# Query tiles between two stages: plain rows in DRAM, tiles with a home across both stages, and a later slot for scaling the output weights

## The edit

The DRAM tensor of the queries has the shape (tile, copy, 128 rows, 512) instead of (tile, 4 groups of heads, 96 rows, 512); so a store writes 128 whole rows, and a load of four heads gathers three blocks of 32 rows. The attention's query tile and the ring of turned queries are allocated once for both stages. The first stage zeroes the tile's last 32 rows and loads the queries of the first tile into it at step 16. It no longer waits at its end for the query stores and the row stores; the attention waits for them where it loads or overwrites. The four scalings of the output weights move from ahead of slot 0 into the ends of GpSimd's slots 12 to 15.

```diff
-        QF, QP, QT = t.sb("QF", [P, D]), t.sb("QP", [P, 2, D], BF16), t.sb("QT", [P, GRP, DC, P], BF16)
+        QF, QP, QT = t.sb("QF", [P, D]), t.sb("QP", [P, 2, D], BF16), g.query_ring
...
                     for piece in range(3):
-                        sp.dma_start(q_scratch[m, :, piece * HD:(piece + 1) * HD, :],
-                                     QT[:, r].rearrange("p c r -> p (c r)")).then_inc(q_out[r], 16)
+                        sp.dma_start(q_scratch[m, piece], QT[:, r].rearrange("p c r -> p (c r)")).then_inc(g.q_out[r], 16)
...
+                if n == NT:
+                    sp.wait_ge(g.q_out[0], 48)
+                    for k in range(4):
+                        sp.dma_start(g.queries[0:3 * HD, 4 * k:4 * k + 4, :],
+                                     q_scratch[0, :, k * HD:(k + 1) * HD, :].rearrange("v d (h r) -> v d h r", h=4)
+                                     ).then_inc(g.queries_in[k], 16)
...
             sp.wait_ge(bp_in, 16)
-            for r in range(GRP):
-                sp.wait_ge(q_out[r], NT // GRP * 48)
             for i in range(TERNS):
                 sp.wait_ge(tern_out[i], SLICES // TERNS * 16)
-            sp.wait_ge(x_out, (NT - KEPT) * 16)
...
+SCALE_AT = HEADS - DC
...
             def load_queries(q, k):
 
-                if q:
-                    sp.wait_ge(scored, 2 * ((q - 1) * HEADS + 4 * k + 3) + 2)
+                sp.wait_ge(g.q_out[q % GRP], (q // GRP + 1) * 48)
+                sp.wait_ge(scored, 2 * ((q - 1) * HEADS + 4 * k + 3) + 2)
                 sp.dma_start(QT[0:3 * HD, 4 * k:4 * k + 4, :],
-                             q_scratch[q, k].rearrange("p (h r) -> p h r", h=4)).then_inc(qt_in[k], 16)
+                             q_scratch[q, :, k * HD:(k + 1) * HD, :].rearrange("v d (h r) -> v d h r", h=4)
+                             ).then_inc(qt_in[k], 16)
...
-            for k in range(4):
-                load_queries(0, k)
             sp.dma_start(wp[:], Wp).then_inc(wp_in, 16)
...
-            pool.wait_ge(wp_in, 16)
-            for c in range(DC):
+
+            def scale_projection(c):
+
+                if c == 0:
+                    pool.wait_ge(wp_in, 16)
                 nc.gpsimd.tensor_scalar(wp[:, c, :], wp[:, c, :], g.VS[:, c:c + 1], None, ALU.mult).then_inc(wp_scaled, 1)
...
+                if 0 <= s - SCALE_AT < DC:
+                    scale_projection(s - SCALE_AT)
...
-        q_scratch = nc.dram_tensor("q_scratch", (NT, 4, 3 * HD, D), BF16, kind="Internal").ap()
+        q_scratch = nc.dram_tensor("q_scratch", (NT, 3, P, D), BF16, kind="Internal").ap()
```

More of the change, by code:

```diff
@@ L726, in bit_ffn_and_queries @@
         raw_in, tern_out = [t.sem(f"raw_in{k}") for k in range(RAWS)], [t.sem(f"tern_out{k}") for k in range(TERNS)]
-        v_in, q_out = [t.sem(f"v_in{k}") for k in range(VR)], [t.sem(f"q_out{k}") for k in range(GRP)]
+        v_in, g.q_out = [t.sem(f"v_in{k}") for k in range(VR)], [t.sem(f"q_out{k}") for k in range(GRP)]
+        g.queries_blank = t.sem("queries_blank")
+        g.queries_in = [t.sem(f"queries_in{k}") for k in range(4)]
         g.first_keys_in, g.keys_in = t.sem("first_keys_in"), [t.sem(f"keys_in{k}") for k in range(4)]
-        wq_in, bq_in, bp_in, bp_blank, x_out = (t.sem(k) for k in ("wq_in", "bq_in", "bp_in", "bp_blank", "x_out"))
+        wq_in, bq_in, bp_in, bp_blank, g.x_out = (t.sem(k) for k in ("wq_in", "bq_in", "bp_in", "bp_blank", "x_out"))
         xn, xmax, xstep, xinv, xshift, xq = (t.sem(k) for k in ("xn", "xmax", "xstep", "xinv", "xshift", "xq"))
@@ L803, in _ @@
                     sp.wait_ge(x_done, m + 1)
-                    sp.dma_start(x_scratch[:, m - KEPT, :], g.X[:, m, :]).then_inc(x_out, 16)
+                    sp.dma_start(x_scratch[:, m - KEPT, :], g.X[:, m, :]).then_inc(g.x_out, 16)
             sp.wait_ge(bp_in, 16)
-            for r in range(GRP):
-                sp.wait_ge(q_out[r], NT // GRP * 48)
             for i in range(TERNS):
                 sp.wait_ge(tern_out[i], SLICES // TERNS * 16)
-            sp.wait_ge(x_out, (NT - KEPT) * 16)
         @block.tensor
@@ L985, in _ @@
                     if m >= GRP:
-                        act.wait_ge(q_out[m % GRP], m // GRP * 48)
+                        act.wait_ge(g.q_out[m % GRP], m // GRP * 48)
                     nc.scalar.copy(QT[:, m % GRP], pQT).then_inc(qt, 1)
@@ L1028, in _ @@
             pool.memset(g.bp[:], 0.0).then_inc(bp_blank, 1)
+            pool.wait_ge(bp_blank, 1)
+            pool.memset(g.queries[3 * HD:4 * HD].rearrange("p h r -> p (h r)").bitcast(U32), 0).then_inc(g.queries_blank, 1)
+            pool.wait_ge(g.queries_blank, 1)
             pool.wait_ge(powered, 1)
@@ L1228, in attention_and_ffn @@
         wp = t.sb("wp", [P, DC, D])
-        QT = t.sb("QT", [P, HEADS, P], BF16)
+        QT = g.queries
         SS = t.sb("SS", [P, RING, KEYS])
@@ L1259, in attention_and_ffn @@
             t.sem(k) for k in ("scored", "scaled", "biased", "exped", "unpacked", "weighed"))
-        turned, blank, o_kept, p_kept = (t.sem(k) for k in ("turned", "blank", "o_kept", "p_kept"))
+        turned, o_kept, p_kept = (t.sem(k) for k in ("turned", "o_kept", "p_kept"))
         inverted, normed, o_turned, ot, projected, gained, stats, averaged = (
@@ L1343, in load_up @@
                     sp.wait_ge(*used(position - PLACES + 1))
+                else:
+                    sp.wait_ge(g.x_out, (NT - KEPT) * 16)
                 sp.dma_start(place(position, 0, 2 * D), up_scratch[j]).then_inc(w_in[position % PLACES], 16)
@@ L1400, in scores @@
                 if u == 0 and half == 0:
-                    pe.wait_ge(blank, 1)
-                if half == 0 and i % 4 == 0:
-                    pe.wait_ge(qt_in[i // 4], u // HEADS * 16 + 16)
+                    pe.wait_ge(g.queries_blank, 1)
+                if half == 0 and i % 4 == 0 and u < HEADS:
+                    pe.wait_ge(g.queries_in[i // 4], 16)
+                if half == 0 and i % 4 == 0 and u >= HEADS:
+                    pe.wait_ge(qt_in[i // 4], u // HEADS * 16)
                 if half == 0 and u == 0:
@@ L1606, in _ @@
             pool.wait_ge(powered, 1)
-            pool.memset(QT[3 * HD:4 * HD].rearrange("p h r -> p (h r)").bitcast(U32), 0).then_inc(blank, 1)
-            pool.wait_ge(blank, 1)
-            pool.wait_ge(wp_in, 16)
-            for c in range(DC):
+            def scale_projection(c):
+                if c == 0:
+                    pool.wait_ge(wp_in, 16)
                 nc.gpsimd.tensor_scalar(wp[:, c, :], wp[:, c, :], g.VS[:, c:c + 1], None, ALU.mult).then_inc(wp_scaled, 1)
@@ L1747, in keep_turned_rows @@
                     act.wait_ge(upped, m // GROUP * HC1)
+                else:
+                    act.wait_ge(g.x_out, (NT - KEPT) * 16)
                 nc.scalar.copy(XT[:, 0, :, k * P:(k + 1) * P], pM[:].rearrange("p (c n) -> p c n", c=DC)).then_inc(xhigh, 1)
@@ L1841, in build @@
                                   kt_scratch, v_scratch)
+        with ExitStack() as late:
+            both = Tensors(nc, late, "")
+            g.queries, g.query_ring = both.sb("queries", [P, HEADS, P], BF16), both.sb("query_ring", [P, GRP, DC, P], BF16)
             bit_ffn_and_queries(nc, g, a["w12_1"], a["w3_1"], a["Wq"], a["bq"], a["bp"], kt_scratch, v_scratch, q_scratch, x_scratch,
                                 up_scratch, down_scratch)
[L1844 to L1847, removed]
+            attention_and_ffn(nc, g, a["Wp"], q_scratch, x_scratch, e_scratch, up_scratch, down_scratch, out)
+            g.before.clear()
+            nc.all_engine_barrier()
+            g.before.lifetime.close()
 def kernel(**inputs):
```

## What the kernel has to compute

```python
q = (x @ Wq + bq).reshape(1, B * N, H, hd)
q = jnp.transpose(q * scale, (0, 2, 1, 3))
q = _fq_sym(q, axis=-1)
...
attn = jnp.einsum('bhqd,bhkd->bhqk', q, k)
attn = jax.nn.softmax(attn.astype(jnp.float32), axis=-1)
attn = _fq_unsigned(attn, axis=-1)
out = jnp.einsum('bhqk,bhkd->bhqd', attn, v)
out = jnp.transpose(out, (0, 2, 1, 3)).reshape(B, N, C)
return out @ Wp + bp
```

## Where the time went without the edit

| what | value |
|---|---|
| time, median of three runs | 1482.06 us |
| the profiled execution | 1478.97 us |
| its span | 1477.2 us |
| VectorE busy | 1233.1 us (83%) |
| TensorE busy | 1156.4 us (78%) |
| ScalarE busy | 993.8 us (67%) |
| GpSimd busy | 834.0 us (56%) |
| DMA, mean | 185 GB/s |
| 476 to 492 us | no matmul, DMA share 0.60, 233 GB/s |
| 492 to 499.4 us | no matmul, DMA share 0.22, 79 GB/s |

### Profiler output for the unedited kernel

One profiled execution on the slowest core, in us unless ns is written; L12 is line 12 of the kernel. 1 busy time (PEld: TensorE's weight loads), 2 busy tenths in 40 slices (PEclk: granted clock), 3 DMA queues, 4 the chain that ended last, 5 costly groups with the idle time before them and its releaser, 6 DMA issues.

```text
span 1477.2 us, 26013 instructions
## 1 busy us (share of the span) xinstructions
PE 1156.4 (78%) x8944; PEld 627.0 (42%) x8944; DVE 1233.1 (83%) x2172; ACT 993.8 (67%) x1249; POOL 834.0 (56%) x868
## 2 busy tenths in 40 slices
PE   2788884699997188788788778778878888887886
PEld 1344442355553023234444444444444443553554
DVE  5899996678885299999989998998999998999711
ACT  3869975879994167766766765775766776676622
POOL 5445541111110267777876876776777777777731
PEclk9899996799999556668989999988998997999999
DMA  7655736514557355555656656656666756657633
GB/s 284 235 171 171 217 91 222 185 52 141 143 161 261 112 179 184 167 179 187 216 184 207 206 184 206 199 184 202 208 189 204 226 179 209 212 183 225 216 99 103
DMA packets 288741, 272.65 MB, mean 185 GB/s; under 512 B 59745, under 2 KB 226657, under 8 KB 285794
## 3 DMA queue, kind: packets, MB, share of 16 engines
q1 hardware_dynamic: 276642, 266.67, 56.9%
q10 hardware_dynamic: 11968, 4.33, 1.1%
HBM read 174.33 MB, written 96.60 MB: 183 GB/s over the span
## 4 chain that ended last, share of the span: by engine, by line
POOL 20%; issue 15%; PE 14%; DVE 12%; DMA 3%; ACT 1%; SPq 0%; POOLq 0%; DVEq 0%; ACTq 0%
POOL at_ET L1626 15%; DVE at_SS L1532 8%; PE at_pM L1448 3%; DVE at_EW L1541 3%; PE at_pS L1412 3%; PE at_pG L1479 3%; PE at_pG L1492 2%; POOL at_nbias L1617 2%; DMA at_EP<-e_scratch 2%; PE at_pO L1425 1%; POOL at_HT L1667 1%; PE at_pM L1447 1%; DMA e_scratch<-at_EW 1%; POOL at_ON L1635 1%; POOL at_OT L1675 0%
## 5 line engine op out<-in xcount | busy, mean ns | idle before, releaser
L1717 ACT ACTIVATE at_E<-at_SS,at_nbias 128x2048 uint8<-128x2048 f32 x256 | 512.6, 2002 | 274.1 <-POOL at_nbias L1617 273.8
L1532 DVE TENSOR_SCALAR_CACHE_REDUCE at_SS<-at_pS,NQS 128x1024 f32<-128x1024 f32 x512 | 634.7, 1267 | 48.4 <-PE at_pS L1412 47.9
L1626 POOL CAST at_ET<-at_EP 128x2048 f16<-128x2048 uint8 x256 | 483.7, 1890 | 39.6 <-DMA at_EP<-e_scratch 30.9
L1412 PE MATMUL at_pS<-KT,at_QT 128*128 128x512 bf16 x1024 | 357.8, 436 | 84.5 <-DVE at_SS L1532 56.5
L1425 PEld LDWEIGHTS at_pO<-VI,at_ET 128*128 128x128 f16 x4096 | 168.7, 99 | 226.7 <-POOL at_ET L1626 172.2
L1425 PE MATMUL at_pO<-VI,at_ET 128*128 128x32 f16 x4096 | 183.4, 180 | 102.1 <-POOL at_ET L1626 82.4
L1479 PE MATMUL at_pG<-X 128*128 128x256 f16 x1408 | 205.1, 275 | 16.0 <-DVE VM L1561 13.4
L1541 DVE STREAM_TRANSPOSE at_EW<-at_E 128x512 uint32<-128x512 uint32 x256 | 181.0, 707 | 17.5 <-DMA e_scratch<-at_EW 8.8
L1479 PEld LDWEIGHTS at_pG<-X 128*128 128x128 f16 x1408 | 134.6, 98 | 105.8 <-issue 38.6
L1617 POOL TENSOR_SCALAR at_nbias<-at_low 128x1 f32<-128x1 f32 x256 | 73.5, 287 | 181.6 <-DVE at_SS L1532 171.8
L1412 PEld LDWEIGHTS at_pS<-KT,at_QT 128*128 128x128 bf16 x1024 | 72.3, 101 | 162.8 <-DVE at_SS L1532 87.4
(11 more groups left out here) (210 smaller groups left out, 1691.1 us busy)
## 6 DMA issues: line engine op xcount, KB each, us to landing
e_scratch<-at_EW SPq DMA_DIRECT2D x256, 256.0 KB, 2.1
at_EP<-e_scratch SPq DMA_DIRECT2D x256, 256.0 KB, 3.1
X<-up_scratch SPq DMA_DIRECT2D x88, 256.0 KB, 3.3
fq_raw<-in_w SPq DMA_DIRECT2D x24, 704.0 KB, 5.6
VI<-in_w SPq DMA_DIRECT2D x16, 1024.0 KB, 6.5
X<-down_scratch SPq DMA_DIRECT2D x88, 128.0 KB, 2.9
kt_scratch<-mx_KTS SPq DMA_DIRECT2D x16, 512.0 KB, 4.9
KT<-kt_scratch SPq DMA_DIRECT2D x16, 512.0 KB, 9.0
```

The source lines that it names most:

```text
L1412: ins = nc.tensor.matmul(pS[:, half, 512 * w:512 * w + 512], QT[:, i, :], g.KT[:, head_of(u), lo:lo + 512], start=True, stop=True)
L1532: nc.vector.tensor_scalar(SS[:, u % RING, half * HALF:(half + 1) * HALF], pS[:, half, :], g.NQS[:, q, h:h + 1], None, ALU.mult, ALU.min, a ...
L1626: nc.gpsimd.tensor_copy(ET[:, r].rearrange("p g k (a j) -> p g k a j", a=4), EP[:, r].bitcast(U8).rearrange("p (a g j k) -> p g k a j", a= ...
L1717: nc.scalar.activation(E[:, u % 2, :], SS[:, u % RING, :], ACT.Exp, bias=nbias[:, h:h + 1], scale=-1.0, accum_out=total[:, q % 2, h:h + 1] ...
```

## On the chip

New time over old: 0.9848, so faster.

The changed kernel takes 1459.64 us, the median of four runs (1458.84 to 1460.55), against 1482.3 us of the kernel before in four runs beside it. The ratio is 0.9848, with a 95% interval from 0.9831 to 0.9865: 22.7 us, or 1.5%, less.

A forecast was written before the change was run, and what follows sets the result against it. The prediction took the idle handover to attention as the limit, waiting for SyncE to issue the last query stores and for their landing. 19 + 2 + 8 - 1 - 3 = 25 us saved; forecast 1458 us, range 1449 to 1472.

The forecast's parts named there:

- Attention starts at about 480 us, 19 us earlier: Handover from the feed-forward and query stage: attention starts at about 480 instead of 499.45 us, 19 us saved.
- The four-block stores occupy about four of sixteen DMA engines: Last query stores of the first stage: 96 to 99 GB/s read as four of sixteen engines; plain rows should use all.
- A quarter of the entries for each queue lets SyncE finish while the keys drain: End of the first stage: plain rows put a quarter of the entries in each ring; SyncE finishes at about 480 us.
- Scores start at once (2 us), and the scaling no longer stands ahead of the first bias (8 us): Start of attention: first query tile already loaded, 2 us; first bias about 3.5 instead of 11.4 us after first score, 8 us.
- The units already scored return about 1 us, the scalings 3: Early attention: two units already scored return about 1 us; four scalings in slots 12 to 15 return 0.8 each, 3 us.
- All of it reaches the end: Attention loop: the 25 us are gained at the head of a steady loop, so they reach the end.
- The three-block query loads of attention cost little: Attention's query loads: three engines, about 1.3 us instead of 0.3, but prefetched and queued after the weight exchange; little cost expected.
- The strong counter-case, 60 us: Attention: each of 60 query loads delays the weight exchange by 1 us, time about 1517 us; slower given 0.07.

## Review

### Why the prediction was right, and where it was off

The forecast was 1458 us (1449 to 1472) and the time is 1459.64 us. (The terms of the forecast, 25 us off 1482.06, give 1457.) The main cause of the 22.7 us is the layout of the query tensor in DRAM: stores in four blocks of rows move about 96 GB/s, a store of plain rows 380 or more, and the stage could not end before SyncE had issued the slow ones. With the old layout put back alone (four-block stores, one-block loads), the handover (from the last query copy to the first instruction of attention) took 17.41 us instead of 5.52 and the kernel 1473.64 us, 14.0 more. The other parts were worth less: with the waits for landing put back alone the kernel took 7.7 us more, with the scaling put back ahead of slot 0 7.5 more. Each of these differences is uncertain by several us, and they add up to more than the whole.

- **Attention starts at about 480 us, 19 us earlier.** It starts at 479.51, 19.94 us earlier. 18.46 us of that are the handover (23.98 to 5.52 us); the other 1.48 us had already been there at the last query copy, and come from ahead of the handover. The split is seen in two runs: with the old layout put back alone the handover grew by 11.9 us, with the waits for landing put back alone by 6.3.
- **The four-block stores occupy about four of sixteen DMA engines.** Right. Stores in two blocks (one unused row left in the middle of the 128) move 48 to 51 GB/s at a DMA share of 0.13, which is 2 of 16 engines; the three-block loads of the first tile 60 to 76 where they are alone; stores in four blocks 94 to 100 at a share of 0.27, which is 4.3 engines: about 24 GB/s for each block. A store of 128 plain rows moves 380 to 385. The Trainium skill states the rule in "DMA: Bandwidth & Descriptors", section "Why a DMA increments its semaphore by 16 and not by 1": the number of engines is the largest one up to 16 that divides the slowest dimension of both access patterns. By that rule, 4, 3 and 2 blocks give as many engines and 128 rows give 16; the traces agree for two and four blocks by these shares, and for three and for 128 rows by the rates.
- **A quarter of the entries for each queue lets SyncE finish while the keys drain.** The outcome is as forecast: SyncE issued its last nine stores in 8.99 us with plain rows, 19.34 us with four blocks and 29.80 us with two. That a full queue is what holds it up fits, but no run measured how many entries a queue takes.
- **Scores start at once (2 us), and the scaling no longer stands ahead of the first bias (8 us).** Together 10 us; the first bias moved from 13.41 to 3.91 us after the start of attention, 9.5 us. With the scaling put back ahead of slot 0, the first exponentials came 11.2 us later and the kernel took 1467.09 us.
- **The units already scored return about 1 us, the scalings 3.** They returned 0.98 us, and 3.58 us of which 1.04 came back in the next two units: 2.54 net. At unit 20 the sum is 25.93 us, where 25 had been added up.
- **All of it reaches the end.** The step that held least. In the two profiled executions the lead (by how much earlier the exponentials of a unit start; attention has 256 units, one for each tile and head) falls from 25.93 to 19.25 us between unit 20 and the last, unit 255. Part of this lies in the execution compared with: the profiled one of before took 1478.97 us, 3.3 below its median, and by medians the gain is 22.7 us. Against that same execution five other kernels lose on the way too: 5.9 us with the old layout put back, 4.8 with the waits for landing put back, 3.1 with plain rows alone in the kernel before, 4.6 with the scaling put back ahead of slot 0 and 11.9 with stores in two blocks. Much of it goes with TensorE's granted clock. These are the last 15 units in the kernel before and in the changed one (start and end, us; busy us of TensorE, its weight loads, VectorE, ScalarE and GpSimd; granted clock, DMA share, GB/s):

```profile
1341.24:1394.15 52.91, 44.69 (x433) 25.57 (x432) 48.81 (x84) 35.71 (x42) 37.75 (x38) 1.00 0.67 213
1317.51:1374.90 57.39, 48.26 (x434) 26.77 (x433) 49.18 (x84) 35.53 (x42) 37.76 (x38) 0.93 0.62 197
```

So 4.5 of the 6.7 us are lost in these units alone, with the same work. The clock was at the upper of its two levels (2.4 GHz) all through before; in the changed kernel it stood at the lower (1.2 GHz) at the start of these units, up to 1322.1 us, and from 1342.5 to 1346.0 us, there after 3.06 us in which TensorE was idle. The five other kernels fit in between: 54.4 and 54.5 us at 0.96, 55.8 at 0.94, 56.4 and 57.2 at 0.93. The other way round, units 208 to 224 took 59.1 us at 0.93 before and 56.1 at 1.00 in the changed kernel, and gave 3.0 us back. In 19 runs of the kernel before, those with a mean granted clock of 0.892 or more took 1472.4 to 1477.3 us, those with 0.882 or less 1483.7 to 1490.5. That the clock causes the loss is not shown by a run of its own, and 2.5 us are lost in units 80 to 96 at the same clock (0.94) in both. That the forecast came within 2 us is in part luck: at unit 20 the lead was 0.9 us above its sum, and by the medians 3.2 us of it were lost on the way.

- **The three-block query loads of attention cost little.** By the DMA packets of the traces, a load of three blocks is spread over 2.1 to 2.5 us in the median, one of one block over 0.8 us, so a load costs the queue 1.3 to 1.7 us more, where 1.0 had been put. The delay does reach the exchange of the attention's weights through `e_scratch`: the store issued within 3.5 us after such a load landed after 3.6 to 3.8 us in the mean in the five kernels with three-block loads, and after 2.7 to 2.9 us in the two with one block. But little of that reaches the end: the kernel with one-block loads put back lost 5.9 us on the way, kernels with three blocks 3.1 to 6.7 us (11.9 in the one execution with stores in two blocks). GpSimd's wait for the weights coming back from there was 33.4 to 40.2 us in the five kernels with three-block loads, and 30.9 and 28.8 us in the two with one block, so a cost of a few us is not ruled out and stays open. The strong counter-case, 60 us, did not come. Where nothing hides such loads they are dear: with plain rows alone in the kernel before, the output weights, queued behind the first tile's loads, took back 4.9 of the 12.8 us by which attention started earlier, and the kernel took 1474.74 us.

### What to carry to other kernels

When a stage ends, look at the DMA rate of its last transfers: a rate far below that of the others with a low engine share points to the shape of the transfer, and rows laid out so that one transfer is one run of many rows can be worth more than removing the wait for it. A slow transfer costs even when nobody waits for its data, if the engine that issues it must get through its list before the next stage begins. What the next stage needs first (its first tile) is best loaded in the stage before, and what it needs late (scaled weights) best prepared in its slots, where idle time carries part of the work: here four scalings of 1.6 us each cost 2.5 us in all.

### What the runs showed of the hardware

Each outer block of a transfer of 1 KB rows moved about 24 GB/s: 48 to 51 for two blocks, 60 to 76 for three, 94 to 100 for four, and 380 to 385 for 128 plain rows. A one-row gap in the middle of 128 rows was enough to bring a store from 380 to 49 GB/s.

A transfer queued behind three-block loads inherited their slowness: the 1 MB of output weights took 8.7 us to land behind four of them, 5.1 us behind four one-block loads, each on a queue that was empty before.
